# Second expert layer: tokens sorted without gaps, 23 masked passes over 16 tiles, weights fetched from main memory pass by pass

**Profile.** The page is one execution under the profiler, slowest core; times in us unless marked ns, Lnnn a source line. Parts: engine busy times, 40 slices in busy tenths (PEclk is TensorE's granted clock), DMA queues, the critical chain, the costliest instruction groups (busy, mean ns, idle before and its releaser), DMA issues. The chain is left out here.

```text
span 859.0 us, 20505 instructions
## 1 busy us (share of the span) xinstructions
PE 715.8 (83%) x8024; PEld 359.3 (42%) x8024; DVE 658.8 (77%) x1317; ACT 526.6 (61%) x1028; POOL 238.3 (28%) x295
## 2 busy tenths in 40 slices
PE   5999978887736999963989999999999999946880
PEld 2333236553426999961412222222222222236770
DVE  7887985446875555537799999999999999664555
ACT  3763622365713444425629999999999999624453
POOL 0130010204216767552473300100000100006773
PEclk9999989997856999985958999999999999767995
DMA  3440010000082311221756650403300000032123
GB/s 101 98 100 3 1 24 5 4 3 1 0 302 95 110 48 50 38 61 60 205 129 148 170 126 2 88 16 75 73 16 2 2 2 9 4 128 84 50 50 101
DMA packets 40968, 55.47 MB, mean 65 GB/s; under 512 B 9210, under 2 KB 31234, under 8 KB 40490
## 3 DMA queue, kind: packets, MB, share of 16 engines
q1 hardware_dynamic: 36906, 46.04, 20.1%
q0 software_dynamic: 3968, 8.13, 3.5%
HBM read 35.22 MB, written 14.55 MB: 58 GB/s over the span
## 5 line engine op out<-in xcount | busy, mean ns | idle before, releaser
L1063 DVE TENSOR_REDUCE arena<-psum 128x1 f32<-128x1024 f32 x256 | 292.8, 1217 | 10.4 <-PE psum L932 10.4
L1201 ACT ACTIVATE arena<-psum 128x512 f32<-128x512 f32 x512 | 276.5, 597 | 18.7 <-PE psum L961 11.4
L932 PE MATMUL psum<-arena 56*128 56x512 bf16 x512 | 164.5, 404 | 4.7 <-DVE arena L1063 3.6
L974 PE MATMUL psum<-arena 128*32 128x256 f32 (+1 forms) x1944 | 163.4, 408 | 5.9 <-issue 5.9
L961 PE MATMUL psum<-arena 59*128 59x512 bf16 x512 | 158.4, 390 | 0.1
L369 PE MATMUL psum<-arena 128*128 128x128 f32 x808 | 108.1, 281 | 0.4 <-DVE arena L420 0.4
L369 PEld LDWEIGHTS psum<-arena 128*128 128x128 f32 x808 | 102.0, 198 | 0.7 <-DVE arena L420 0.7
L974 PEld LDWEIGHTS psum<-arena 128*32 128x32 f32 x1944 | 38.8, 108 | 107.5 <-issue 61.6
L932 PEld LDWEIGHTS psum<-arena 56*128 56x128 bf16 x512 | 28.9, 95 | 115.6 <-DVE arena L1063 97.9
L485 POOL DMA_INDIRECT rows_y<-arena x62 | 62.6, 1009 | 37.7 <-DVE arena L434 31.9
L396 PE MATMUL psum<-arena 128*128 (+1 forms) x496 | 66.5, 277 | 2.8 <-ACT arena L464 2.0
(11 more groups left out here) (314 smaller groups left out, 1059.5 us busy)
## 6 DMA issues: line engine op xcount, KB each, us to landing
arena<-scr_q SPq DMA_DIRECT2D x32, 224.0 KB
arena<-scr_k SPq DMA_DIRECT2D x15, 448.0 KB
arena<-in_f_up SPq DMA_DIRECT2D x1, 4096.0 KB, 14.0
arena<-rows_y SPq DMA_DIRECT2D x12, 256.0 KB, 4.8
scr_q<-arena SPq DMA_DIRECT2D x6, 384.0 KB, 5.3
arena<-in_f_down SPq DMA_DIRECT2D x1, 2048.0 KB, 17.0
arena<-in_f_up SPq DMA_DIRECT2D x1, 2048.0 KB, 9.4
rows_x<-xn SPq DMA_DIRECT2D x5, 256.0 KB, 13.0
```

Source lines behind the costliest of these rows:

```text
L932: mm = pe.matmul(ps[:, bank + half, :], q[rows, k, qh, h, qt * P:(qt + 1) * P], kk[rows, k, h, half * BLK:(half + 1) * BLK], start=True, s ...
L974: mm = pe.matmul(ps[32 * h:32 * h + 32, 7, at], va[:, kb, (st % NG) * HG + h, :], pt[:, (u % 3) * HG + h, at], start=kb == 0 and half != 1 ...
L1063: dve.tensor_reduce(mx[:, qh, h * 4 + qt:h * 4 + qt + 1], ps[:, bank:bank + 2, :].rearrange("p a b -> p (a b)"), X, ALU.max).then_inc(S("a ...
L1201: act.activation(pt[:, (u % 3) * HG + h, :], ps[:, bank_of(i), :], ACT.Exp, scale=float(HD) ** -0.5).then_inc(S("a1_exp"), 1)
```

**Starting point.**

| what | before |
|---|---|
| time, median of 3 runs | 855.79 us (855.08 to 859.73) |
| the profiled execution's own time | 860.77 us |
| its span | 859.0 us |
| mean granted TensorE clock | 0.903 |
| PE busy over the span | 715.8 us (83%) |
| DVE, ACT, POOL busy over the span | 658.8 us, 526.6 us, 238.3 us |
| PE busy 800 to 823 us, of 23 | 18.41 us, granted clock 1.00 |
| PE busy 837 to 859 us, of 22 | 0.00 us |

**Reference program.**

```python
def _L1_ffn_ref(hidden_states, Wr, W1, b1, Wo, bo, gamma, beta):
    x = hidden_states.reshape(-1, H)                    # 2048 x 128
    router_logits = x @ Wr.T                            # 8 experts
    expert_idx = jnp.argmax(jax.nn.softmax(router_logits, axis=-1), axis=-1)
    inter = jnp.zeros((x.shape[0], W1.shape[2]), dtype=x.dtype)   # 2048 x 512
    for e in range(E):
        mask = (expert_idx == e)[:, None].astype(x.dtype)
        inter = inter + mask * jax.nn.gelu(x @ W1[e] + b1[e], approximate=False)
    y = inter @ Wo + bo + x
    mu = jnp.mean(y, axis=-1, keepdims=True)
    var = jnp.mean(jnp.square(y - mu), axis=-1, keepdims=True)
    out = (y - mu) * jax.lax.rsqrt(var + LN_EPS) * gamma + beta
    return out.reshape(B, S, H)
...
x = x + _L0_attn_ref(_layernorm(x, axis=-1), ...)
x = x + _L0_ffn_ref(_layernorm(x, axis=-1), ...)
x = x + _L1_attn_ref(_layernorm(x, axis=-1), ...)
x = x + _L1_ffn_ref(_layernorm(x, axis=-1), ...)
```

**Change tried.** Tokens are sorted by expert with no gaps, into exactly 16 tiles, each gathered once and kept in SBUF (`e_x`, with the bias-added `xn` in one half and `x + beta` in the other). A tile that holds tokens of several experts is passed once for each: 23 passes (`PASSES`) each have an expert and a tile number, worked out by VectorE. In a pass SyncE fetches the 264 KB of the pass's first weights and bias from main memory, addressed by a register, into one of four slots; TensorE reads the tile number into a register one pass ahead; ScalarE adds the bias inside four Gelus of 128 columns; and VectorE adds the product, times a 0/1 mask of the tokens that the pass's expert owns, to the tile. Statistics, root (a power of -0.5 on GpSimd with one Newton step on VectorE for the first 14 tiles, a square root on ScalarE for the last two), scale, gamma and `x + beta` follow tile by tile within the loop, and GpSimd scatters each finished tile straight to the output. `x + beta` is made by GpSimd in and after the attention layer ahead. The first expert layer keeps its functions, with other names.

```diff
@@ -181,6 +181,11 @@
     return (tiles_of(top) + 3) // 4 * 4
+def columns_of(top):
+    return width_of(top) if top == 2 else NT
...
+def route1_dve(c):
+    name, s, dve, own, ps, S = "f1", c.mem, c.dve, c.own_dve, c.psum, c.sem
+    choose_dve(c, name, None, 1)
+    begin, below, begun, first_tile, rank = (s[v] for v in ("begin", "below", "more", "tiles", "rank"))
+    before, count = counts_of(c)
+    dve.wait_ge(S(name + "_counted"), 1)
+    dve_step(c, dve.tensor_tensor(below[:], s["lower"][:].rearrange("p (a b) -> p a b", b=NE),
+                                  count.unsqueeze(1).broadcast_to([P, NE, NE]), ALU.mult))
+    dve_step(c, dve.tensor_reduce(begin[:], below[:], X, ALU.add))
+    dve_step(c, dve.tensor_tensor(s["row"][:], begin[:].unsqueeze(1).broadcast_to([P, NT, NE]), before, ALU.add))
+    spots_dve(c, name, 1, (s["first"][:, 0:NT, :],))
+    dve_step(c, dve.tensor_scalar(begun[:], begin[:], 0.0, None, ALU.add))
+    dve_step(c, dve.tensor_scalar(first_tile[:], begun[:], 7, None, ALU.logical_shift_right))
+    own.on(dve.scalar_tensor_tensor(rank[:], first_tile[:], float(NT - 1), s["order"][:], ALU.min, ALU.subtract))
+    dve.wait_ge(S(name + "_found"), 1)
+    dve.tensor_scalar(s["source"][:], ps[:, 5, 0:NT], -1.0, 0.0, ALU.add, ALU.max).then_inc(S(name + "_sourced"), 1)
+    after, owner, steps, tile, place = (s[v] for v in ("after", "owner", "steps", "tile", "place"))
+    dve.wait_ge(own.sem, own.n)
+    over = lambda v: v[:].unsqueeze(2).broadcast_to([P, PASSES, NE])
+    each = lambda v: v[:].unsqueeze(1).broadcast_to([P, PASSES, NE])
+    dve_step(c, dve.tensor_tensor(after[:], over(steps), each(rank), ALU.is_ge))
+    dve_step(c, dve.tensor_reduce(owner[:], after[:], X, ALU.add))
+    own.on(dve.tensor_scalar(s["expert"][:], owner[:], -1.0, None, ALU.add))
+    dve_step(c, dve.scalar_tensor_tensor(tile[:], steps[:], float(NE + 1), owner[:], ALU.add, ALU.subtract))
+    dve.tensor_copy(s["tile_no"][:], tile[:]).then_inc(S(name + "_owned"), 1)
+    dve_step(c, dve.scalar_tensor_tensor(place[:], tile[:], float(P), s["number"][:, 0:1].broadcast_to([P, PASSES]), ALU.mult, ALU.add))
+    dve_step(c, dve.tensor_tensor(after[:], over(place), each(begin), ALU.is_gt))
+    dve_step(c, dve.tensor_reduce(place[:], after[:], X, ALU.add))
+    dve_step(c, dve.tensor_tensor(s["mask"][:], place[:], owner[:], ALU.is_equal))
...
+def rows1_sp(c, part, blocks):
     at = slice(blocks[0] * TPB, (blocks[-1] + 1) * TPB)
-    c.sp.dma_start(c.rows_x[k].rearrange("(p t) d -> p t d", p=P)[:, at, :], c.mem["xn"][:, at, :]).then_inc(c.sem(name + "_rows"), 16)
+    to = c.pairs.rearrange("(t p) (k d) -> p t k d", p=P, d=D)[:, at, part, :]
+    c.sp.dma_start(to, c.mem[("xn", "x")[part]][:, at, :]).then_inc(c.sem("f1_rows"), 16)
...
+GROUPS = ((0, 4), (4, 8), (8, 11), (11, 13), (13, 14), (14, 15), (15, 16))
+BY_POWER = 5
+W_SLOTS = 4
+VARIANCE_AT = (12, 16, 19, 21, 22, 23, 24)
+POWER_AHEAD = {4: 1, 8: 2, 11: 3, 13: 4}
+APPLY_AT = (13, 14, 15, 16, 17, 17, 18, 18, 20, 20, 21, 22, 22, 23, 24, 24)
 def ffn1_memory(c, w):
-    sorted_memory(c, w, 1, F)
-    for n in ("bo", "gamma", "beta"):
-        c.load("f1_" + n, w["f1_" + n].partition_broadcast(P), [P, D])
-    c.sb("e_down", [P, 1, F])
-    c.sb("f1_off", [P, NT])
-    c.sb("e_bias", [P, NE, FC])
-def ffn1_sp(c, w, x, out):
-    for name in ("up", "down", "bias"):
-        source = w["f1_" + name]
-        c.sp.dma_start(c.mem["e_" + name][:], source).then_inc(c.sem("f1_weights"), 16)
-    c.weights = 48
-    results_sp(c, "f1", 1, c.rows_y[1])
-    for n in range(NB):
-        c.sp.wait_ge(c.sem("f1_done"), n + 1)
-        c.sp.dma_start(block_of(out, n), x[:, n * TPB:(n + 1) * TPB, :]).then_inc(c.sem("out"), 16)
-    c.sp.wait_ge(c.sem("out"), 16 * NB)
+    c.load("f1_bo", w["f1_bo"].partition_broadcast(P), [P, D])
+    c.load("f1_gamma", w["f1_gamma"].partition_broadcast(P), [P, D])
+    sorted_memory(c, 1)
+    for name, shape in (("e_w", [P, W_SLOTS, F + FC]), ("rank", [P, NE]), ("after", [P, PASSES, NE]), ("owner", [P, PASSES]), ("tile", [P, PASSES]),
+                        ("place", [P, PASSES]), ("mask", [P, PASSES]), ("e_x", [P, NT, 2 * D]), ("e_xt", [P, NT, P]),
+                        ("e_down", [P, 1, F]), ("f1_v", [P, NT]), ("f1_r", [P, NT]), ("f1_e", [P, NT]), ("f1_half", [P, 1])):
+        c.sb(name, shape)
+    c.sb("expert", [P, PASSES], I32)
+    c.sb("tile_no", [P, PASSES], I32)
+def tile_of_pass(c, engine, p):
+    return engine.value_load(c.mem["tile_no"][0:1, bass.ds(p, 1)], min_val=0, max_val=NT - 1)
+def ffn1_sp(c, w):
+    S = c.sem
+    c.sp.dma_start(c.mem["e_down"][:], w["f1_down"]).then_inc(S("f1_weights"), 16)
+    c.weights = 16
+    c.sp.wait_ge(S("f1_owned"), 1)
+    for p in range(PASSES):
+        e = expert_of(c, c.sp, p)
+        if p >= W_SLOTS:
+            c.sp.wait_ge(S("f1_acted"), p - W_SLOTS + 1)
+        c.sp.dma_start(c.mem["e_w"][:, p % W_SLOTS, :], merged(w["f1_up"][:, bass.ds(e, 1), :])).then_inc(S(f"f1_picked{p % W_SLOTS}"), 16)
+    c.sp.wait_ge(c.sem("out"), 16 * NT)
 def ffn1_dve(c, x):
-    m, dve, own, S = c.mem, c.dve, c.own_dve, c.sem
-    bc = lambda v, k: m[v][:].unsqueeze(1).broadcast_to([P, k, D])
+    m, dve, own, ps, S = c.mem, c.dve, c.own_dve, c.psum, c.sem
     last = slice(3 * TPB, NT)
     dve.wait_ge(own.sem, own.n)
     dve.tensor_scalar(m["rs"][:, last], m["mv"][:, last, 1], 1e-5, None, ALU.add).then_inc(S("n_var"), 1)
@@ -670,118 +722,198 @@
     dve_step(c, dve.reciprocal(m["rs"][:, last], m["rs"][:, last]))
     norm_rows(c, x, 3)
     dve.wait_ge(S("f1_tables"), c.tables)
-    route_dve(c, "f1", None, 1)
-    y, bn, mv, rs, off, back = m["xn"], m["bn"], m["mv"], m["rs"], m["f1_off"], m["e_back"][:, 0]
-    dve.wait_ge(S("f1_rows"), c.rows)
-    experts_dve(c, "f1", 1, False, x)
-    m["f1_biased"] = own.n
-    def statistics(n):
-        dve.wait_ge(S("f1_summed"), n + 1)
-        for t in range(n * TPB, (n + 1) * TPB):
-            own.on(dve.bn_stats(bn[:, t, :], y[:, t, :]))
+    route1_dve(c)
+    xs, xt, bn, mv, v, r, e = (m[k] for k in ("e_x", "e_xt", "bn", "mv", "f1_v", "f1_r", "f1_e"))
+    mask, biased = m["mask"], {}
+    dve.wait_ge(c.loads.sem, c.loads.n)
+    dve.wait_ge(S("f1_owned"), 1)
+    def take(k):
+        dve.wait_ge(S("f1_turned"), k + 1)
+        dve.tensor_copy(xt[:, k, :], ps[:, (4, 6)[k % 2], 0:P]).then_inc(S("f1_copied"), 1)
+        biased[k] = own.on(dve.tensor_tensor(xs[:, k, 0:D], xs[:, k, 0:D], m["f1_bo"][:], ALU.add))
+    tiles = {0: tile_of_pass(c, dve, 0)}
+    def gain(p):
+        tile = bass.ds(tiles[p], 1)
+        dve.wait_ge(own.sem, biased[min(p, NT - 1)])
+        if p:
+            dve.wait_ge(S("f1_ready"), p)
+        dve.wait_ge(S("f1_down"), p + 1)
+        y = merged(xs[:, tile, 0:D])
+        dve.scalar_tensor_tensor(y, ps[:, 5 + 2 * (p % 2), 0:P], mask[:, p:p + 1], y, ALU.mult, ALU.add).then_inc(S("f1_ready"), 1)
+        if p + 1 < PASSES:
+            tiles[p + 1] = tile_of_pass(c, dve, p + 1)
+    def statistics(k):
+        dve.wait_ge(S("f1_ready"), k + NE)
+        dve_step(c, dve.bn_stats(bn[:, k, :], xs[:, k, 0:D]))
+        own.on(dve.bn_aggr(mv[:, k, :], bn[:, k, :]))
+    def variance(g):
+        at = slice(*GROUPS[g])
         dve.wait_ge(own.sem, own.n)
-        for t in range(n * TPB, (n + 1) * TPB):
-            own.on(dve.bn_aggr(mv[:, t, :], bn[:, t, :]))
-        dve.wait_ge(own.sem, own.n)
-        at = slice(n * TPB, (n + 1) * TPB)
-        dve.tensor_scalar(rs[:, at], mv[:, at, 1], 1e-12, None, ALU.add).then_inc(S("f1_var"), 1)
-    def scales(n):
-        at = slice(n * TPB, (n + 1) * TPB)
-        dve.wait_ge(S("f1_root"), n + 1)
-        dve_step(c, dve.reciprocal(rs[:, at], rs[:, at]))
-        dve.scalar_tensor_tensor(off[:, at], mv[:, at, 0], -1.0, rs[:, at], ALU.mult, ALU.mult).then_inc(S("f1_off"), 1)
-    def finish(n):
-        at = slice(n * TPB, (n + 1) * TPB)
-        if n < 2:
-            dve.wait_ge(S("f1_gained"), n + 1)
+        dve.tensor_scalar(v[:, at], mv[:, at, 1], 1e-12, None, ALU.add).then_inc(S("f1_var"), 1)
+    def root(g):
+        at = slice(*GROUPS[g])
+        dve.wait_ge(S("f1_root"), g + 1)
+        if g < BY_POWER:
+            dve_step(c, dve.scalar_tensor_tensor(e[:, at], v[:, at], -0.5, r[:, at], ALU.mult, ALU.mult))
+            dve_step(c, dve.tensor_tensor(e[:, at], e[:, at], r[:, at], ALU.mult))
+            dve_step(c, dve.scalar_tensor_tensor(r[:, at], e[:, at], 1.5, r[:, at], ALU.add, ALU.mult))
         else:
-            dve.wait_ge(S("f1_scaled"), n + 1)
-            dve_step(c, dve.tensor_tensor(back[:, at, :], back[:, at, :], bc("f1_gamma", TPB), ALU.mult))
-        dve.tensor_tensor(x[:, at, :], x[:, at, :], back[:, at, :], ALU.add).then_inc(S("f1_done"), 1)
-    statistics(0)
-    statistics(1)
-    scales(0)
-    statistics(2)
-    scales(1)
-    statistics(3)
-    scales(2)
-    scales(3)
-    for n in range(NB):
-        finish(n)
```

(227 more changed lines are left out.)

132 lines of the change are left out of this document (58 added, 74 removed).

**Forecast.** TensorE was taken to bound the second expert layer: passes from 782 us, 23 x 2.15 = 49.5 us and 1.5 us lag to 833, then 8 us to 841, 18 us less than 859.0; predicted 838 us, 829 to 849.

**Outcome.** Faster: a run takes 1.6% less time than it did.

| what | before | after |
|---|---|---|
| time, median | 855.88 us (855.08 to 859.73, 4 runs) | 842.64 us (840.91 to 845.37, 4 runs) |
| ratio, 95% interval | 1 | 0.984, 0.9806 to 0.9874 |
| span of the profiled execution | 859.0 us | 844.1 us |
| mean granted TensorE clock | 0.903 | 0.905 |
| first gather to the end of the last product | 59.8 us | 57.1 us |

The account below looks back on a forecast made before the run.

Parts of the forecast that it names:

- this mechanism: Second expert layer's ending: store, reload, bias sum, statistics, scaling, output, 22.6 us behind the last tile, goes; finished rows scatter under later passes.
- GpSimd sets the pace, and TensorE takes over at 1.9 to 2.2 us a pass.: Second expert layer: GpSimd's gathers and scatters pace it at 2.6 us a tile; afterwards TensorE's matmuls, 1.9 to 2.2 us.
- The sum: Second expert layer: passes from 782, 23 x 2.15 = 49.5 us plus 1.5 us lag to 833, then 8 us: 841.
- Passes start at 782.: Start of the second expert layer's passes: first weights asked for about 778, once owners are known, landing about 3.5 us later.
- ScalarE takes at most 1.9 us for its four pieces.: In each pass, four 128x128 pieces replace one Gelu and a copy, at 0.48 us each, at most 1.9 us.
- The last tile's gain, statistics, root, scaling, issue and scatter take 8 us behind the passes.: End of the second expert layer: these steps take 8 us after passes end at 833, giving 841.
- VectorE at 2.1 us a pass: Passes of the second expert layer: VectorE has some 2.1 us of small steps in the second half, an estimate.
- The strongest way to the other side: the fetches don't overlap, 3.5 us each, 868 us.: Register-addressed 264 KB weight fetches run without overlap: 23 passes take 80 us, kernel about 868 us; slower given 0.04.

**Why the prediction was right, and which of its terms were not.**

**Outcome.** The forecast was 838 us (829 to 849) and faster; measured were 842.64 us, ratio 0.984 (0.9806 to 0.9874). Direction and range hold; the gain was put at 18 us and was 13 by the medians.

**Main cause.** The change is faster mainly because the ending of the layer (statistics, root, scaling, output) now lies in large part under the passes. Before, 22.7 us followed the last product; after, 12.3 us. That is 10.4 of the 13.1 us by which the stretch from the first gather to the end got shorter; the passes gave the other 2.7 us. With the roots and finishing steps moved behind the passes again and nothing left out, the passes took 5.5 us less, but 33.3 us followed them, and the kernel took 859.2 us against 842.6, 1.0037 (1.0004 to 1.007) of the kernel before: the whole gain was gone. Some 9 of those 33.3 us came from powers that stood behind scatters in that order (29.1 us of GpSimd's work against 20.3 us for 16 scatters alone); without them it would be about 850 us, an estimate that no run tested. So hiding the ending is worth some 8 of the 13 us by that estimate, and the quicker passes would keep the rest. The forecast had this mechanism, with 14.6 us for it; 10.4 us came.

**"GpSimd sets the pace, and TensorE takes over at 1.9 to 2.2 us a pass."** Right as to the engines for most of the loop. From 786 to 819 us TensorE is busy 32.5 of 33.0 us, and its passes start 1.9 us apart in the mean. Over the whole stage, with its start and its end, it is 57.1 us for 23 passes, 2.5 us each, against 59.8 us and 2.6 us before. The sum took 2.15 us a pass and 1.5 us of lag, 51.0 us from the first product to the last; measured were 52.6 us (779.2 to 831.8 us). That it came so near is partly luck, as the errors cancel: the middle was faster, the first passes slower (products of 2.07 us in place of 1.06, at a granted clock of 0.50, the level of 1.2 GHz, from 779 to 784 us, after TensorE had been busy for 5.1 of the 19 us from 760 to 779 us), and towards the end TensorE waited 4.3 us for VectorE.

**"Passes start at 782."** They started at 779.2 us: the first fetch was asked for at 776.1 us, not 778, and landed after 2.8 us, not 3.5. The first gather, too, was issued 1.8 us earlier than in the kernel before (1.1 us of it from ahead of the layer).

**"ScalarE takes at most 1.9 us for its four pieces."** Mis-sized, without effect: four Gelus of 128 columns with bias took 1.14 us. By the Trainium skill, "ScalarE: Activation LUTs", section "Rules for kernel authors", one costs about 0.3 us plus 0.83 ns an element; worked out from that page 0.41 us, an estimate. The trace has 0.368 us for one, and four in 1.14 us start 0.26 us apart, as they overlap.

**"The last tile's gain, statistics, root, scaling, issue and scatter take 8 us behind the passes."** This is the term that failed: it was 12.3 us. With passes that started 2.8 us early and took 1.6 us more, these 4.3 us make up the difference between the 841 us of the sum and the 844.1 us of the span. The last tile's own work is shorter than put, 5.8 us from the start of its gain to the end. But the gain started 6.4 us after its product was done, because VectorE was behind by then. The forecast had VectorE at 2.1 us a pass beside TensorE's 2.15 and no backlog. In fact the last 11 gains, from 807.9 to 838.3 us, came 2.8 us apart: VectorE was busy 1.9 us a pass, and the rest went into waits, 5.0 us in all for GpSimd's power of -0.5 and 1.9 us behind gains, where the tile number of the next pass is loaded, and into small gaps. VectorE is there one serial chain of its own steps and of waits, and TensorE, ScalarE and the scatters wait on that chain. Three runs show both halves. With the powers off GpSimd (a cheap VectorE step in their place, so that the root's value is left out) the stretch from the first gather to the end fell from 69.3 to 65.0 us. With one of two finishing steps left out it fell to 65.5 us, while the waits for the powers grew from 5.0 to 7.4 us. With both it fell to 59.4 us (833.4 us in all), and TensorE's waits for the gains disappeared. Part of each difference, up to 0.8 us, stands ahead of the first power, where none of these edits acts. Of the 5.0 us of waits about half is the power's place in GpSimd's order behind the scatters: with these given to SyncE as plain stores 2.5 us were left.

The steps are small and many. By the Trainium skill, "VectorE: DVE Perf Modes", section "The TRN2 errata", VectorE's operations from SBUF pay a fixed extra latency per instruction. The trace agrees that most of a small step's time doesn't depend on its size: a step on 128x4 elements takes 0.16 us, one on 128x128, 32 times as many, 0.35 us. The three small steps that refine a root thus cost VectorE 0.6 us for each of five groups.

**"The strongest way to the other side: the fetches don't overlap, 3.5 us each, 868 us."** It didn't happen: TensorE waited 1.2 us in all, for the first fetch. The fetches overlap each other: the 23 start within 43 us, 1.9 to 2.0 us apart in the mean, and land after 3.0 us. What fetches one after the other would cost with four slots was not measured. With one weight slot in place of four, a harsher case, the kernel took 923.2 us in its one run and a pass 6.35 us, as the fetch then stands in a ring with product and Gelu, at a lower granted clock (0.72 from 780 to 910 us).

**What stays open.** How much a power placed better in GpSimd's order, with all of the computation kept, would give was not tried; the run without any power on GpSimd was 4.4 us faster by the medians, and bounds it by about that. What VectorE's loads of the tile number cost was not tried either. Nor was an ending behind the passes with its powers made early.

**What to carry to other kernels.**

Moving a batched ending under a loop is worth its length only if the engine that does the ending keeps step: add up its steps for the passes that carry the ending, with each wait for another engine in the sum, not the mean over the loop. A small operation handed to an engine that also issues DMAs waits behind those issues, and an in-order consumer that waits for it delays everything behind itself; two causes in one such chain add up, so taking either away shows only its own part. Weights can be fetched from main memory for each pass at next to no cost when the slots cover fetch, product and activation together: four slots did here, and with one the whole ring was paid, not the fetch alone. Two and three slots were not tried. And when an overlap is taken away to price it, look whether the new order brings waits of its own, as the powers behind scatters did here, before the whole difference is put down to the overlap.

**What the runs showed of the hardware that was not expected.**

- GpSimd's power of -0.5 is dear for so few elements: 1.05 us on 128x4, 0.88 on 128x3, 0.72 on 128x2, 0.57 on 128x1, that is some 0.42 us and 0.16 us an element of each partition.
- SyncE's fetches of 258 KB, addressed by a register, were issued every 1.8 to 2.0 us in most passes and landed in 3.0 us by the median, up to 794 us beside a gather of 128 KB every 1.25 us; the DMA engines moved 209 GB/s from 786 to 799 us, and TensorE was busy for all of these 13 us.
- With one slot TensorE, idle for some 2.7 us ahead of each pass, was granted a mean clock of 0.71 between 800 and 900 us, a mix of its two levels (1.2 and 2.4 GHz), and eight products took 1.15 to 2.07 us, against 1.06 us at 1.00 in the changed kernel. The passes lost time on the clock as well as in the gaps.
